# Cross-attention and FFN, one core: x loads moved to GpSimd's queue, order of h tiles, squares, roots and residuals changed

## What was changed

GpSimd issues the loads of x for groups 5, 6 and 7 on its own queue, behind the factors of the fourth tile of group n+1, in place of SyncE at the end of its step. From step 2 on, the fourth tile of h of a group (high half, low half, transpose) goes ahead of the scaled x's tiles 2 and 3. The squares of tile 0 precede the roots of the group before. The first residual of the next group, with its statistics, precedes the final sum of the group before. Step 1 gets a like order.

```diff
@@ -332,11 +332,14 @@
                     sp.wait_ge(scores_mm, 3)
                     transpose_x(3, [0])
                 transpose_h(n, [2])
+                if n > 1:
+                    transpose_h(n, [3])
                 if n == 1:
                     transpose_x(3, [1, 2, 3])
                 elif n + 2 < GROUPS:
                     transpose_x(n + 2, [2, 3])
-                transpose_h(n, [3])
+                if n == 1:
+                    transpose_h(n, [3])
                 sp.wait_ge(result_made, n)
                 sp.dma_start(out[(n - 1) % 2, (n - 1) // 2], result[:, :, :]).then_inc(stored, 16)
                 if n < LAST:
@@ -348,9 +351,6 @@
                     transpose_h(n + 1, [1])
                 if n + 3 < GROUPS:
                     transpose_x(n + 3, [1])
-                if n + 4 < GROUPS:
-                    sp.wait_ge(x2_made, TILES * (n + 2))
-                    load_x(n + 4)
 
             transpose_h(0, [0])
             transpose_h(0, [1])
@@ -456,6 +456,12 @@
                 nc.gpsimd.tensor_tensor(shift2[:, j:j + 1], minus_mean2[:, j:j + 1], rstd2[:, j:j + 1],
                                         ALU.mult).then_inc(shift2_made, 1)
 
+            def load_x(m):
+
+                if m < GROUPS:
+                    pool.wait_ge(x2_made, TILES * (m - 2))
+                    pool.dma_start(x_of[m][:, :, :], x[m % 2, m // 2]).then_inc(x_loaded[m], 16)
+
             def step(n, more=True):
                 if more:
                     bound_of_x(n + 3)
@@ -465,6 +471,7 @@
                     factor_of_x(n + 3)
                 rstd_of_x2(n + 1, 2)
                 rstd_of_x2(n + 1, 3)
+                load_x(n + 4)
 
             rstd_of_x(0)
             rstd_of_x(1)
@@ -501,6 +508,7 @@
             factor_of_x(4)
             rstd_of_x2(2, 2)
             rstd_of_x2(2, 3)
+            load_x(5)
             step(2)
             step(3)
             step(4)
@@ -1011,13 +1019,16 @@
                 if n == 1:
                     high_x(3, 0)
                     high_x(3, 1)
+                if n > 1:
+                    high_half(n, 3)
                 if q < GROUPS:
                     high_x(q, 2)
                     high_x(q, 3)
-                roots(n - 1)
                 square(n, 0, 0)
                 square(n, 0, 1)
-                high_half(n, 3)
+                if n == 1:
+                    high_half(1, 3)
+                roots(n - 1)
                 square(n, 1, 0)
                 square(n, 1, 1)
                 if r < GROUPS and n > 1:
@@ -1353,25 +1364,35 @@
 
                 m, q, r = n + 1, n + 2, n + 3
                 add_squares(n - 1, 3)
+                if n > 1:
+                    low_half(n, 3)
                 if q < GROUPS:
                     low_x(q, 2)
                     low_x(q, 3)
                 if r < GROUPS:
                     stats_of_x(r)
-                finish(n - 1)
-                add_squares(n, 0)
+                if n == 1:
+                    finish(n - 1)
+                    add_squares(n, 0)
                 if r < GROUPS:
                     dve.wait_ge(stats1_made, r + 1)
                     mean_of_x(r)
-                low_half(n, 3)
+                if n == 1:
+                    low_half(n, 3)
                 residual(m, 0)
                 stats_of_x2(m, 0)
                 stats_ready(m, 0)
-                add_squares(n, 1)
+                if n == 1:
+                    add_squares(n, 1)
                 mean_of_x2(m, 0)
+                if n > 1:
+                    finish(n - 1)
+                    add_squares(n, 0)
                 residual(m, 1)
                 if r < GROUPS:
                     low_x(r, 0)
+                if n > 1:
+                    add_squares(n, 1)
                 stats_of_x2(m, 1)
                 stats_ready(m, 1)
                 low_half(m, 0)
@@ -1403,19 +1424,18 @@
                 low_x(3, 1)
                 low_x(3, 2)
                 low_x(3, 3)
-                finish(0)
-                add_squares(1, 0)
+                stats_of_x(4)
+                dve.wait_ge(stats1_made, 5)
+                mean_of_x(4)
                 low_half(1, 3)
-                stats_of_x(4, [0, 1])
                 residual(2, 0)
                 stats_of_x2(2, 0)
                 stats_ready(2, 0)
+                mean_of_x2(2, 0)
+                finish(0)
+                add_squares(1, 0)
+                residual(2, 1)
                 add_squares(1, 1)
-                mean_of_x2(2, 0)
-                stats_of_x(4, [2, 3])
-                dve.wait_ge(stats1_made, 5)
-                mean_of_x(4)
-                residual(2, 1)
                 stats_of_x2(2, 1)
                 stats_ready(2, 1)
                 low_half(2, 0)
```

## The program it belongs to

```python
x = x + xattn(layernorm(x), ctx_1024, mask, Wq, bq, Wk, bk, Wv, bv, Wo, bo)
#   softmax(Q K^T / sqrt(512)) V Wo + bo,  Q = q @ Wq + bq, K = c @ Wk + bk, V = c @ Wv + bv
x = x + ffn(layernorm(x), theta, phi, theta_noise, phi_noise)
#   real = h @ cos(theta + theta_noise); imag = h @ sin(phi + phi_noise)
#   sqrt(real * real + imag * imag)
```

## Where the time went without the edit

| what | value |
|---|---|
| time, median of 3 runs (lowest to highest) | 247.79 us (247.49 to 249.16) |
| the profiled execution: its own time, its span | 246.76 us, 245.0 us |
| TensorE matmul busy | 231.7 us, 95% of the span |
| VectorE, ScalarE, GpSimd busy | 182.5, 158.0, 70.2 us |
| mean granted TensorE clock | 0.997 |
| x load (`xb<-in_x`, 1024 KB), issue to landing | 5.9 us median, 5 issues |
| output store (1024 KB), issue to landing | 4.3 us median, 7 issues |
| GpSimd, one tile's variance sum (L449), power (L453) | 297 ns, 547 ns mean |
| VectorE statistics of one tile of x (L1116) | 680 ns mean |
| VectorE final sum of a group (L1246) | 2286 ns mean |

### Its profile

The page is one execution under the profiler, slowest core; times in us unless marked ns, Lnnn a source line. Parts: engine busy times, 40 slices in busy tenths (PEclk is TensorE's granted clock), DMA queues, the critical chain, the costliest instruction groups (busy, mean ns, idle before and its releaser), DMA issues.

```text
span 245.0 us, 4124 instructions
## 1 busy us (share of the span) xinstructions
PE 231.7 (95%) x1342; PEld 122.8 (50%) x1342; DVE 182.5 (75%) x363; ACT 158.0 (65%) x275; POOL 70.2 (29%) x188
## 2 busy tenths in 40 slices
PE   6999899999999799989897999999999999999993
PEld 2898437457544454444343544454445444444472
DVE  1776899978897899688875987698849765765452
ACT  2322787971678748984799159925995599348442
POOL 1002175710628047104520453024410230133000
PEclk9999999999999999999999999999999999999998
DMA  6999998998266864996689666936694624626722
GB/s 192 373 421 387 379 286 150 171 324 241 46 179 141 153 216 90 243 184 209 94 171 191 140 197 107 285 73 221 122 180 87 201 54 77 214 44 67 235 86 86
DMA packets 69935, 44.82 MB, mean 183 GB/s; under 512 B 63670, under 2 KB 63926, under 8 KB 67485
## 3 DMA queue, kind: packets, MB, share of 16 engines
q1 hardware_dynamic: 68965, 43.37, 66.8%
q0 software_dynamic: 288, 1.05, 2.5%
q10 hardware_dynamic: 664, 0.18, 0.4%
HBM read 20.42 MB, written 8.39 MB: 118 GB/s over the span
## 4 chain that ended last, share of the span: by engine, by line
PE 32%; DVE 24%; DMA 19%; SPq 8%; issue 7%; POOL 5%; ACT 5%; DVEq 0%; ACTq 0%; POOLq 0%
DMA xb<-in_x 8%; DMA angle_n<-in_theta_noise 7%; DVE stats L1116 4%; PE re L597 4%; PE re L598 4%; PE re L599 4%; PE im L597 3%; PE im L598 3%; PE im L599 3%; DVE h_split L1217 3%; DVE stats L1192 3%; DVE wv L1246 3%; DMA angle_w<-in_x 3%; DVE x L1186 2%; SPq L309 2%
## 5 line engine op out<-in xcount | busy, mean ns | idle before, releaser
L660 PE MATMUL score_bank<-a_split,angle_w 128*128 128x77 f16 x240 | 37.8, 199 | 0.0
L597 PE MATMUL re<-w_hi,hT 128*128 128x512 f16 x96 | 36.4, 380 | 1.4 <-DMA hT<-h_split 1.3
L599 PE MATMUL re<-w_hi,hT 128*128 128x512 f16 x96 | 36.4, 379 | 0.0
L598 PE MATMUL re<-w_lo,hT 128*128 128x512 f16 x96 | 36.4, 379 | 0.0
L1217 DVE SCALAR_TENSOR_TENSOR h_split<-h,h_split 128x512 f16<-128x512 f32 x32 | 21.7, 680 | 16.4 <-ACT h_split L910 15.6
L906 ACT ACTIVATE h<-x,shift,rstd 128x512 f32<-128x512 f32 x20 | 16.2, 811 | 26.9 <-POOL shift L456 26.9
L597 PE MATMUL im<-w_hi,hT 128*128 128x512 f16 x84 | 31.8, 379 | 0.0
L599 PE MATMUL im<-w_hi,hT 128*128 128x512 f16 x84 | 31.8, 379 | 0.0
L598 PE MATMUL im<-w_lo,hT 128*128 128x512 f16 x84 | 31.8, 379 | 0.0
L449 POOL TENSOR_TENSOR veps<-mv,eps 128x1 f32<-128x1 f32 x28 | 8.3, 297 | 74.8 <-DVE mv L1199 74.8
L660 PEld LDWEIGHTS score_bank<-a_split,angle_w 128*128 128x128 f16 x240 | 22.3, 98 | 8.5
(11 more groups left out here) (213 smaller groups left out, 526.8 us busy)
## 6 DMA issues: line engine op xcount, KB each, us to landing
out_rows<-wv SPq DMA_DIRECT2D x7, 1024.0 KB, 4.3
xb<-in_x SPq DMA_DIRECT2D x5, 1024.0 KB, 5.9
xTb<-in_xT SPq DMA_DIRECT2D x3, 1024.0 KB, 8.8
angle_w<-in_x SPq DMA_DIRECT2D x2, 1024.0 KB, 6.1
wk<-in_Wk SPq DMA_DIRECT2D x2, 512.0 KB, 5.5
wqT<-in_WqT SPq DMA_DIRECT2D x4, 256.0 KB, 7.2
wv<-in_Wv SPq DMA_DIRECT2D x1, 1024.0 KB, 12.7
wo<-in_Wo SPq DMA_DIRECT2D x1, 1024.0 KB, 15.5
```

The costliest lines, as they stand in the source:

```text
L597: nc.tensor.matmul(bank_[:, :], hT[j][:, 0, k, :], w_hi[part][:, k, :], start=(k == 0), stop=False)
L598: nc.tensor.matmul(bank_[:, :], hT[j][:, 0, k, :], w_lo[part][:, k, :], start=False, stop=False)
L599: last = nc.tensor.matmul(bank_[:, :], hT[j][:, 1, k, :], w_hi[part][:, k, :], start=False, stop=(k == CH - 1))
L660: last = nc.tensor.matmul(score_bank[:, KEYS * tile:KEYS * tile + KEYS], xnT[:, tile, term // 2, k, :], a_split[term % 2][:, k, KEYS * bat ...
```

## A guess before measuring

The prediction took a VectorE loop of 26.45 us a turn as the bound in steps 1 to 4. Changed to 25.5 to 26.7 us over three loads, it saves 0.8 us: 247.0 us, range 244.9 to 249.2.

## On the chip

About level: a run takes 0.47% more time than it did.

The changed kernel takes 249.01 us (median of 15 runs, 248.29 to 250.14); the kernel before, run beside it, took 247.84 us (246.96 to 249.16). The ratio is 1.0047, with a 95% interval from 1.003 to 1.0064. That is 1.2 us slower, small but clear of its uncertainty.

The account below looks back on a forecast made before the run.

Parts of the forecast that it names:

- The new order: On VectorE, final sum (2.20 us), one sum of squares, one low half leave the pre-residual stretch; about 1 us gain stays.
- Which loop bounds the kernel: Steps 1 to 4: a loop through VectorE, 26.45 us a turn, sets the pace; TensorE waits only 4.1 us from 90 us.
- The issue time: Load of x on GpSimd, behind the fourth tile's mean and factors: issued near 126.3 instead of 125.17, over 1 us later.
- The landing: Load of x, no longer queued behind two transposes: 6.46 us may become about 5.5.
- TensorE's waits: On TensorE: waits for pT should go, but hT's first tile, which the loop sets, will take them over.
- The other side: GpSimd's load lands 2.5 us later each step; statistics and first residual wait, later second residual delays low half: 249.0 us.
- The likeliest case: Over three loads the loop saves 0.8 us, giving 247.0 us; within 1% had chance 0.69.

## Afterwards

### Why the prediction was wrong

**The main cause.** GpSimd issues the loads of x behind the factors of the fourth tile, late in a loop in which VectorE waits for them. With that move alone, in the old order, the kernel took 253.51 us against 248.18. With the load on GpSimd too but ahead of the factors it took 247.98 us, beside 248.10. The new order of the other engines gives back most of the 5.3 us: with it and the late load the kernel takes 249.01 us, with it and the load on SyncE 247.95 us. The 1.2 us of loss are what is left of the late load. The first of the three loads already goes out 2.98 us late (102.31 instead of 99.33 us), and the new order only keeps the lateness from growing: the last goes out 2.71 us late. At TensorE it shows as longer waits for the transpose of h's third tile, 3.3 us from 90 us on instead of 0.3 us with the load on SyncE.

**Which loop bounds the kernel: right one way only.** The prediction named the loop load, statistics, residuals, low halves, transposes, next load, 26.45 us a turn, and said that TensorE had only 4.1 us of waits to give. A longer turn did cost time: 28.14 us a turn with the load moved alone, and 5.3 us more in all. A shorter one brought little: with the load issued early or by SyncE, the last turn fell to 25.0 to 25.2 us and the time, over all executions, did not fall clear of before. TensorE then bounds it, with 3.3 us of waits left where the load was back on SyncE.

**The issue time: right in kind, a little small in step 2 and far too small for the first load.** It put the issue in step 2 at 126.3 us, over 1 us later than 125.17. Measured against the mean that comes before it, the delay is 1.69 us instead of 0.35, so 1.34 us, where the prediction's own numbers gave 1.1. The profile shows 0.26 us of issue time and the four GpSimd operations of 1.17 us in a row. The first of the three loads was 2.98 us later: SyncE had issued it 0.14 us before that mean, and there the four operations took 2.12 us. The prediction had looked at step 2 alone. For GpSimd's writing of descriptors it allowed up to 1 us; the issuing instruction took 0.62 us on GpSimd and 0.57 on SyncE, and no run separates what the writing adds to the landing.

**The landing: the step that failed.** The prediction had the load land in about 5.5 us instead of 6.46, because it no longer stood behind two transposes. It took 6.71 us in the changed kernel, and from issue to statistics 6.74 us there and 6.82 us with the load alone, against 6.48 us before (the other two loads before took 5.85 and 5.93 us, so 6.46 us was the slowest of three, and the transposes ahead of it had not been shown to be the reason). The turn lost 0.3 us there where 1 us was to be gained. With 6.7 us in place of 5.5 the prediction's own sum, three loads of 1.2 us more, turns its 0.8 us saved into 2.8 us lost, more than the measured 1.2 us but on the right side. With SyncE issuing late the three loads took 5.72, 5.78 and 5.64 us to the statistics, with GpSimd, in the changed kernel, 5.71, 6.74 and 6.84: no difference for the first, 0.96 and 1.20 us for the others. Whether that is GpSimd's queue, or the transposes, which in the one kernel stand behind the load and in the other run beside it, is not shown. The Trainium skill, "DMA: Bandwidth & Descriptors", section "Specifications", gives about 1 us to the first byte for a transfer issued by GpSimd and about 0.6 us for one by SyncE or ScalarE; two of these three pairs differ in that direction, by more than that, and one does not differ.

**The new order: right in kind, too small.** The prediction left about 1 us a turn for moving the final sum (2.20 us) and the low half out of the way of the first residual. The stretch from the statistics to the next fourth mean fell from 19.64 to 18.10 us, 1.54 us. With the final sum back ahead of the residual the kernel took 253.71 us, 4.7 us more than the changed one.

**TensorE's waits: half right.** The wait for pT went, as forecast. The forecast successor was the first tile of hT; it was the third tile (3.3 us) and the scaled x (3.2 us), both in SyncE's stream beside the load in flight. The wait for the scaled x is there from 90 us on in each of the five kernels with the new order, 0.9 to 3.2 us (2.5 us with the load on SyncE), and in none of the three with the old one, so the order of the transposes makes it. What that order costs in time was not tried by itself.

**The other side.** The strongest way to a loss that the prediction named, a load landing 2.5 us later holding up statistics and first residual, at 249.0 us, is the one that came: in step 2 the statistics began at 134.55 us instead of 131.65, 2.9 us later. The later low half, which was to carry the lateness to TensorE, is not what TensorE waited for: it was the third tile's transpose. The likeliest case was put on the side of a gain instead, because of the faster landing that did not come.

### What to carry to other kernels

When a prefetch moves to another engine, look for what stands ahead of it in that engine's program: here, with that move alone, four small operations and the wait for their input lengthened each turn of a loop that waits for the load by 1.7 us (1.33 us of it the issue), and the whole kernel by 5.3 us. Issue the load as soon as its buffer is free, ahead of the engine's own next work. Ask it of each load, not of one: the first here had been issued earlier in its step than the others, and was delayed most. And price a load by its measured time to landing in that kernel unless a row shows a faster one; leaving a queue did not make this one faster.

### What the hardware showed that was not expected

**GpSimd stood still while VectorE read two operands from SBUF, the on-chip memory.** In the changed kernel GpSimd's one-column sum for the first residual begins in the final sum and ends with it:

```profile
138.94 2.27 DVE L1257 TENSOR_TENSOR wv<-angle_n,wk 128x2048 f32<-128x2048 f32 x1
```

```profile
139.32 1.94 POOL L449 TENSOR_TENSOR veps<-mv,eps 128x1 f32<-128x1 f32 x1
...
145.45 0.19 POOL L449 TENSOR_TENSOR veps<-mv,eps 128x1 f32<-128x1 f32 x1 [2.68 <-DVE mv L1210]
```

1.94 us beside the final sum, 0.19 us at 145.45 us. Over the kernel this line's 28 operations took 17.5 us instead of 8.3. So the first residual's early mean helped GpSimd's factors less than its place suggests. The Trainium skill, "SBUF — State Buffer", section "Who interferes with whom", says that a VectorE instruction with two SBUF inputs contends with a GpSimd instruction that reads SBUF, and that the port pair they share is an exclusive lock; the trace agrees, 1.94 us instead of 0.19.

**The granted clock shows in the time of one kernel and not of the other.** With the load back on SyncE, the four runs with a granted clock of 0.999 or 1.0 took 245.69 to 246.88 us, and the six at 0.986 to 0.993 took 247.91 to 249.16 us. The changed kernel took 248.63 to 250.14 us at 0.999 or 1.0 and 248.29 to 250.04 us at 0.989 to 0.993. That its longer loop hides the clock is a reading of these numbers, not shown by a run of its own. The kernel before, run beside the one with the load back on SyncE, took 247.73 to 249.57 us in its seven executions at 0.999 or 1.0. So at that clock the new order with the load on SyncE was faster, by 1.9 us between the medians (246.25 and 248.18), a gain that its median over all clocks, 247.95 us, hides; it rests on four executions.
